# Causal attention: head pairs on the two 64-row halves, two bank pairs for keyed scores and a ring of three banks for the maxima

## The diff under test

Two heads now form a pair whose operands lie on the two 64-row halves of one query tile and one key tile: 48 rows of one head from row 0, 48 rows of the other from row 64, with the maxima as row 48 of each half. The zeroed key rows and their clearing are gone. The first pass issues a pair of matmuls into two banks of the ring of three; a pair shares one turn and one combining of row maxima. The second pass goes by query half (12 steps of at most 512 columns), issues a pair of matmuls into one of two bank pairs (banks 0 to 3), and ScalarE takes the exponential of both banks in one instruction; GpSimd masks both heads in one. Values follow two steps behind and share one bank instead of two. The quad loops are written out, and the interleaving is by columns.

```diff
-        KEYED, SCORE, ATT = 0, 3, 6
-        STEPS = 4 * NB
-        BLOCKS = (0, 4, 1, 5, 2, 6, 3, 7)
+        KEYED, SCORE, ATT = 0, 4, 7
+        ROWS, HALF = 3 * DH, P // 2
...
+        ITEMS = []
+        for q in range(QUADS):
+            for g in range(NPAIR):
+                for k in range(NPIECE):
+                    if k == 2 and (q or g):
+                        ITEMS.append(("turn", q - 1 + g, 1 - g, 0))
+                    ITEMS.append(("piece", q, g, k))
+        ITEMS.append(("turn", QUADS - 1, 1, 0))
...
+        STEPS = [(0, i) for i in range(4)] + [(1, i) for i in (0, 4, 1, 5, 2, 6, 3, 7)]
+        NSTEP = len(STEPS)
+        LAG = 2
...
+        AHEAD = 5
...
-                kst[a] = [sb(f"kst{a}{h}", [P, S], F32R, scope) for h in range(4)]
-            prob = sb("prob", [P, 8, S], F32, scope)
+                kst[a] = [sb(f"kst{a}{g}", [P, S], F32R, scope) for g in range(NPAIR)]
+            prob = sb("prob", [P, 3, 4, CH], F32, scope)
...
-                if later(s - 2):
-                    pe.wait_ge(max_ready, s - 2)
-                if kind == "piece":
-                    i, t0, _, cols, _ = PIECES[k]
-                    pe.matmul(ps[:, bank, 0:cols], qst[a][h // 2][0:96, i * P:(i + 1) * P],
-                              kst[a][h][0:96, t0:t0 + cols], start=True, stop=True).then_inc(score_ready, 1)
+            def score_bank(unit):
+                return SCORE + unit % 3
+            def pe_item(pe, n):
+                kind, q, g, k = ITEMS[n]
+                a, unit, end = q % 3, UNITS_BEFORE[n], UNITS_BEFORE[n + 1]
...
+                if end > 3:
+                    pe.wait_ge(max_ready, end - 3)
...
+                i, t0, keys, _ = PIECES[k]
+                cols = max(keys, 256)
+                for hh in range(2):
+                    rows = slice(HALF * hh, HALF * hh + ROWS)
+                    pe.matmul(ps[:, score_bank(unit + hh), 0:cols], qst[a][g][rows, i * P:(i + 1) * P],
+                              kst[a][g][rows, t0:t0 + cols], start=True, stop=True).then_inc(score_ready, 1)
...
+                for hh in range(2):
+                    to = part_max[:, g, column + step * hh:column + step * hh + 1]
+                    dve.wait_ge(score_ready, unit + hh + 1)
+                    if diagonal:
+                        dve.tensor_tensor_reduce(junk[:, (unit + hh) % 3, 0:keys], ps[:, score_bank(unit + hh), 0:keys],
+                                                 causal_s[:, CH - keys:CH], 1.0, -3e38, ALU.add, ALU.max, to)\
+                           .then_inc(max_ready, 1)
+                    else:
+                        dve.tensor_reduce(to, ps[:, score_bank(unit + hh), 0:keys], AX.X, ALU.max).then_inc(max_ready, 1)
...
+                    def keyed(q, s, g):
+                        a, (half, i) = q % 3, STEPS[s]
+                        if s == 0:
+                            pe.wait_ge(negmax_loaded[g], 32 * (q + 1))
+                        at = NPAIR * (NSTEP * q + s) + g
+                        if at > 1:
+                            pe.wait_ge(prob_ready, at - 1)
+                        w = width(s)
+                        cols = max(w, 256)
+                        s0 = CH * (half + 1) - cols
+                        for hh in range(2):
+                            rows = slice(HALF * hh, HALF * hh + ROWS + 1)
+                            ins = pe.matmul(ps[:, KEYED + 2 * g + hh, 0:cols], kst[a][g][rows, i * P:(i + 1) * P],
+                                            qst[a][g][rows, s0:s0 + cols], start=True, stop=True)
+                        ins.then_inc(keyed_ready, 1)
...
+                            for g in range(NPAIR):
+                                keyed(q, s, g)
+                                for n in range(cuts[NPAIR * s + g], cuts[NPAIR * s + g + 1]):
+                                    pe_item(pe, n)
+                            if s >= LAG:
+                                values(q, s - LAG)
+                            elif q:
+                                values(q - 1, NSTEP + s - LAG)
...
+                        act.activation(prob[:, s % 3, 2 * g:2 * g + 2, 0:w],
+                                       ps[:, KEYED + 2 * g:KEYED + 2 * g + 2, skip:skip + w], ACT.Exp, scale=SCALE)\
+                           .then_inc(prob_ready, 1)
...
+                            pool.affine_select(out=block_, in_=block_, compare_op=ALU.is_ge, fill=0.0, base=0,
+                                               pattern=[[0, 2], [1, P]], channel_multiplier=-1).then_inc(masked_ready, 1)
```

More of the change, by code:

```diff
@@ L344, in build_program @@
             if w <= CH:
-                PIECES.append((i, 0, w, max(w, 256), True))
+                PIECES.append((i, 0, w, True))
             else:
                 first = 384 if w == 640 else CH
[L348 to L368, removed]
+                PIECES.append((i, 0, first, False))
+                PIECES.append((i, first, w - first, True))
+        NPAIR = 2
+        ITEMS = []
@@ new lines, in build_program @@
+        for q in range(QUADS):
[5 more added lines that the diff above has]
+        ITEMS.append(("turn", QUADS - 1, 1, 0))
+        UNITS_BEFORE = [sum(2 if kind == "piece" else 1 for kind, *_ in ITEMS[:n]) for n in range(len(ITEMS) + 1)]
+        FIRST_OF = [ITEMS.index(("piece", q, 0, 0)) for q in range(QUADS)]
@@ new lines, in build_program, with width @@
+        TURN_AT = {(q, g): n for n, (kind, q, g, _) in enumerate(ITEMS) if kind == "turn"}
+        STEPS = [(0, i) for i in range(4)] + [(1, i) for i in (0, 4, 1, 5, 2, 6, 3, 7)]
+        NSTEP = len(STEPS)
+        LAG = 2
+        def width(s):
+            half, i = STEPS[s]
+            return CH - max(0, i - 4 * half) * P
+        DIAGONAL = [i >= 4 * half for half, i in STEPS]
+        MASKS_BEFORE = [NPAIR * sum(DIAGONAL[:s]) for s in range(NSTEP + 1)]
+        NMASK = MASKS_BEFORE[NSTEP]
@@ new lines, in build_program, with items_after @@
+        LAST_STEP = (3, NSTEP - 1)
+        AHEAD = 5
+        def items_after(q):
+            start = min(len(ITEMS), FIRST_OF[q + 1] + AHEAD) if q + 1 < QUADS else len(ITEMS)
+            end = min(len(ITEMS), FIRST_OF[q + 2] + AHEAD) if q + 2 < QUADS else len(ITEMS)
+            total, at, cuts = 2 * sum(width(s) for s in range(NSTEP)), 0, [start]
+            for s in range(NSTEP):
+                for _ in range(NPAIR):
+                    at += width(s)
+                    cuts.append(start + (end - start) * at // total)
+            return cuts
@@ L369, in build_program @@
         qst, kst, vq = [None] * 3, [None] * 3, [None] * 3
         with ExitStack() as scope:
-            def queries(a):
-                qst[a] = [sb(f"qst{a}{g}", [P, S], F32R, scope) for g in range(2)]
-            def keys(a):
-                kst[a] = [sb(f"kst{a}{h}", [P, S], F32R, scope) for h in range(4)]
-            def value_rows(a):
+            for a in (1, 2, 0):
+                qst[a] = [sb(f"qst{a}{g}", [P, S], F32R, scope) for g in range(NPAIR)]
+                kst[a] = [sb(f"kst{a}{g}", [P, S], F32R, scope) for g in range(NPAIR)]
@@ L482, in reciprocal, with load_ones @@
                 dve.reciprocal(rec[:], sums[:]).then_inc(rec_ready, 1)
[L486 to L497, removed]
+            def load_ones(sp, a):
+                for g in range(NPAIR):
+                    for hh in range(2):
+                        r = HALF * hh + ROWS
+                        sp.dma_start(kst[a][g][r:r + 1, :].bitcast(F32), ones_d[:]).then_inc(k_loaded[a], 16)
@@ L499, in load_quad @@
             def load_quad(sp, q, a):
                 b, u = q // 4, q % 4
[L502 to L514, removed]
+                for g in range(NPAIR):
+                    for hh in range(2):
+                        f = 64 * u + 32 * g + DH * hh
+                        for n, part in enumerate((0, 1, 0)):
+                            r = HALF * hh + DH * n
+                            sp.dma_start(qst[a][g][r:r + DH, :].bitcast(F32).rearrange("r (u t) -> r u t", u=2),
+                                         qk_d[part, 0, bass.ds(2 * b, 2), bass.ds(f, DH), :]
+                                         .rearrange("u r t -> r u t")).then_inc(q_loaded[a], 16)
+                        for n, part in enumerate((0, 0, 1)):
+                            r = HALF * hh + DH * n
+                            sp.dma_start(kst[a][g][r:r + DH, :].bitcast(F32).rearrange("r (u t) -> r u t", u=2),
+                                         qk_d[part, 1, bass.ds(2 * b, 2), bass.ds(f, DH), :]
+                                         .rearrange("u r t -> r u t")).then_inc(k_loaded[a], 16)
@@ new lines, in score_bank @@
+            def score_bank(unit):
[3 more added lines that the diff above has]
+                a, unit, end = q % 3, UNITS_BEFORE[n], UNITS_BEFORE[n + 1]
+                if kind == "piece" and g == 0 and k == 0:
+                    pe.wait_ge(q_loaded[a], 16 * 12 * (q // 3 + 1))
```

(204 more changed lines are left out.)

163 lines of the change are left out of this document (42 added, 121 removed).

## The program it belongs to

```python
B, S, E = x.shape                      # 4, 1024, 256
D = E // 16                            # 16 features a head
q, k, v = ((x @ W + b).reshape(B, S, 16, D) for W, b in ((Wq, bq), (Wk, bk), (Wv, bv)))
q, k = _apply_rope(q, cos, sin), _apply_rope(k, cos, sin)
scores = jnp.einsum('bshd,bthd->bhst', q, k) / jnp.sqrt(D)
scores = jnp.where(causal, -jnp.inf, scores)
attn = jax.nn.softmax(scores, axis=-1)
out = jnp.einsum('bhst,bthd->bshd', attn, v).reshape(B, S, E) @ Wo + bo
...
x = x + 0.5 * ffn(layernorm(x))
x = x + attention(layernorm(x))
x = x + 0.5 * ffn(layernorm(x))
```

## The kernel as it stood

| What | Value |
|---|---|
| Median of 3 runs | 1332.43 us (1331.84 to 1336.34) |
| Profiled execution | 1330.6 us from the first to the last instruction |
| Busy over the span: TensorE matmul / its weight load | 1227.3 us (92%) / 884.2 us (66%) |
| Busy over the span: VectorE / ScalarE / GpSimd | 837.8 (63%) / 586.1 (44%) / 517.5 us (39%) |
| Mean granted TensorE clock over the span | 0.964 of full speed |

### One profiled run, no edit

One profiled execution on the slowest core, in us unless ns is written; L12 is line 12 of the kernel. 1 busy time (PEld: TensorE's weight loads), 2 busy tenths in 40 slices (PEclk: granted clock), 3 DMA queues, 4 the chain that ended last, 5 costly groups with the idle time before them and its releaser, 6 DMA issues. The chain is left out here.

```text
span 1330.6 us, 26776 instructions
## 1 busy us (share of the span) xinstructions
PE 1227.3 (92%) x6992; PEld 884.2 (66%) x6992; DVE 837.8 (63%) x2229; ACT 586.1 (44%) x1200; POOL 517.5 (39%) x1057
## 2 busy tenths in 40 slices
PE   5899999999975999999999999999978999999998
PEld 4787887887874555555555455555535888888887
DVE  6567666766656877777777777777713445434441
ACT  4233333333321266666656556666644223333322
POOL 2464565555454122222222222222233355444433
PEclk9999999999996699999999989989978999999999
DMA  5013403312337112322222222232021212122000
GB/s 178 20 45 127 143 32 110 142 62 80 126 127 223 35 39 74 73 73 74 72 72 73 72 74 73 73 73 73 10 71 44 64 32 63 63 63 63 32 16 16
DMA packets 85657, 98.94 MB, mean 74 GB/s; under 512 B 16428, under 2 KB 52012, under 8 KB 85576
## 3 DMA queue, kind: packets, MB, share of 16 engines
q1 hardware_dynamic: 85576, 98.08, 24.5%
HBM read 59.48 MB, written 38.03 MB: 73 GB/s over the span
## 5 line engine op out<-in xcount | busy, mean ns | idle before, releaser
L1101 ACT ACTIVATE prob<-ps 128x512 f32<-128x512 f32 (+5 forms) x768 | 327.7, 501 | 209.3 <-PE ps L1035 208.0
L556 DVE CUSTOM_DVE_ANT_0 junk<-ps,causal_s 128x256 f32<-128x256 f32 (+3 forms) x512 | 253.1, 504 | 96.8 <-PE ps L535 88.2
L1035 PE MATMUL ps<-qst,kst 97*128 97x512 f32 (+9 forms) x768 | 291.4, 397 | 11.6 <-ACT prob L1101 8.2
L1168 POOL TENSOR_SCALAR_AFFINE_SELECT prob<-prob 128x128 f32<-128x128 f32 x512 | 148.7, 292 | 392.5 <-ACT prob L1101 387.2
L535 PE MATMUL ps<-kst,qst 96*128 96x512 f32 (+2 forms) x768 | 279.5, 387 | 17.9 <-DVE part_max L556 6.4
L1035 PEld LDWEIGHTS ps<-qst,kst 97*128 97x128 f32 (+1 forms) x768 | 146.5, 193 | 167.3 <-ACT prob L1101 128.2
L267 POOL TENSOR_TENSOR hl<-hid,hh 128x512 fp32r<-128x512 f32 x128 | 167.8, 1321 | 221.2 <-ACT hh L221 220.2
L183 PE MATMUL ps<-xh,w_h 128*128 128x512 f32 x512 | 206.2, 403 | 12.4 <-DVE hid L245 8.7
L184 PE MATMUL ps<-xl,w_h 128*128 128x512 f32 x512 | 204.5, 399 | 0.0
L185 PE MATMUL ps<-xh,w_l 128*128 128x512 f32 x512 | 204.2, 399 | 0.0
L535 PEld LDWEIGHTS ps<-kst,qst 96*128 96x128 f32 x768 | 151.9, 200 | 61.8 <-DVE part_max L556 23.2
(11 more groups left out here) (101 smaller groups left out, 1446.2 us busy)
## 6 DMA issues: line engine op xcount, KB each, us to landing
qst<-qk_scratch SPq DMA_DIRECT2D x96, 128.0 KB, 2.8
kst<-qk_scratch SPq DMA_DIRECT2D x192, 64.0 KB
qk_scratch<-rope_h SPq DMA_DIRECT2D x32, 256.0 KB, 2.1
qk_scratch<-rope_l SPq DMA_DIRECT2D x32, 256.0 KB, 2.0
v_scratch<-vaug SPq DMA_DIRECT2D x8, 1024.0 KB, 4.5
vq<-v_scratch SPq DMA_DIRECT2D x16, 512.0 KB, 4.2
xin<-x SPq DMA_DIRECT2D x8, 512.0 KB, 3.9
x_scratch<-xo SPq DMA_DIRECT2D x8, 512.0 KB, 3.3
```

Of the source, the lines that this page charges most:

```text
L556: dve.tensor_tensor_reduce(junk[:, ring, 0:keys], ps[:, bank, 0:keys], causal_s[:, CH - keys:CH], 1.0, -3e38, ALU.add, ALU.max, to).then_i ...
L1035: pe.matmul(ps[:, KEYED + at % 3, 0:cols], lhs, qst[a][h // 2][0:rows_used, s0:s0 + cols], start=True, stop=True).then_inc(keyed_ready, 1)
L1101: act.activation(prob[:, 4 * (step % 2) + h, b * cols:(b + 1) * cols], ps[:, KEYED + at % 3, skip:skip + cols], ACT.Exp, scale=SCALE)\
L1168: pool.affine_select(out=block_, in_=block_, compare_op=ALU.is_ge, fill=0.0, base=0, pattern=[[1, P]], channel_multiplier=-1).then_inc(mas ...
```

## Expected

No engine was full: TensorE's fixed order, coupled to ScalarE and VectorE, was the bound, with VectorE taking over after the change. Fifteen quads at 28.5 instead of 34.6 us save 91 us, giving 1241 us, range 1200 to 1292.

## Timing with the edit

Slower: a run takes 9.1% more time than it did.

The changed kernel takes 1463.37 us (median of 3 runs, 1444.75 to 1474.82) against 1332.43 us before: slower, with a ratio of 1.0907 (95% interval 1.0808 to 1.1006). The ratio is taken over undisturbed runs, so it is not the quotient of the two medians. The profiled execution spans 1443.0 us.

The account below looks back on a forecast made before the run.

Parts of the forecast that it names:

- Pairs run together on the row halves: Attention's score matmuls: two on the row halves run together, halving the streaming of both score passes; no profile row showed it.
- VectorE becomes the bound, unfed for 2.8 us a quad: Attention: VectorE's work falls from 26.5 to 25.7 us a quad; with 2.8 us unfed, a quad takes 28.5 us.
- TensorE falls to the low clock: Rival in attention: a quad takes 36 us, adding 21 us, 1353 us in all; chance of slower 0.09.
- a sparser TensorE: Reason given for the low-clock rival: TensorE with less work drops its clock, as the opening showed with 0.81 granted.
- The opening hardly changes: Start of attention, where only maxima run: VectorE, busy 82 of 100 us, was to stay about the same.
- forecast gain of 91 us: Attention: fifteen quads, each falling from 34.6 to 28.5 us, save 91 us.

## Looking back

### Why the prediction was wrong

The kernel was forecast at 1241 us, faster, and took 1463.37 us, slower. **The main cause is TensorE's granted clock, which fell from 0.98 to 0.65 of full speed in attention (520 to 880 us), because the score matmuls put half as many rows to work over time: each contracts 48 rows instead of 96, and a pair runs in about the time of one.** With 63 instead of 48 rows in each half, the same instructions, waits and columns in the loop ran at 0.95 and took 1336.47 us, 1.0022 of the kernel before. The ratio of the change was 1.0907, so about 0.088 of its 0.091 loss is the clock. That the rows do it without any pairs shows the other way round: the kernel before, with its score matmuls cut to 48 and 49 rows, ran at 0.51 and took 1643.7 us.

- **Pairs run together on the row halves: right.** Two matmuls of 64 rows and 512 columns took 0.49 us together, where one of 98 rows took 0.468 us before. The Trainium skill's page "TensorEngine Tiling (Array Packing)", section "Key Properties", says that different tiles can load weights and multiply in parallel. The trace agrees with 0.49 us for the two matmuls and 0.19 us for their two weight loads, as long as one took before.
- **"VectorE becomes the bound, unfed for 2.8 us a quad": this term of the forecast failed.** A quad is four heads, a sixteenth of attention, and was to take 28.5 us: 25.7 of VectorE's work and 2.8 in which it waits. It took 42.7 us, of which VectorE was busy 25.9 and unfed 16.8. The work was sized well; the waiting was not, for the clock above all.
- **"TensorE falls to the low clock" was priced as an unlikely rival: it failed in its chance and its size.** All that makes the kernel slower was given 9%, with a quad of 36 us and 1353 us in all. At the low level eight value matmuls of 512 columns took 1.93 us instead of 1.06, and since all of TensorE's work stands in one order, VectorE and ScalarE waited for it: VectorE was busy 218.6 of 360 us against 273.0 before.
- **The reason given for that rival, a sparser TensorE, was wrong too.** With score matmuls cut to 48 rows in the old kernel, and nothing else changed, TensorE was busy 356 of 360 us, its clock was 0.51, and the kernel took 1643.7 us. With both heads of a pair on the same half, one after the other, it was busy 351 us at 0.50. With every pair issued twice it was busy 309 us, at 0.98, and with 63 rows only 282 us, at 0.95. The Trainium skill's page "TensorE: Matmul & The Clock Gate", part 1 ("What's actually happening"), says the gate is set by how busy TensorE has been recently. Busy time as this trace shows it does not tell it, and the measurement decides.
- **The gain was not there at the high clock either.** With 63 rows VectorE's work was 25.1 us a quad (266.3 us over 170 / 16 = 10.6 quads). But a quad took 33.9 us, 34.9 before and not 28.5: VectorE stood idle 93.7 of 360 us, where it had been 87.0 before, 8.8 us a quad instead of 2.8. From the first exponential to the last attention took 554.3 us, 556.7 before. When each matmul of a pair waited only for its own bank, that gave 9 us at that clock (1327.17 us), in the opening and not in the steady loop: from 520 to 880 us VectorE was busy 258.4 us. The timeline shows VectorE waiting while TensorE runs a value burst of 1.06 us and a keyed pair ahead of the next scores. That this order is the rest of the missing gain is read from the trace: no run that reorders it was made. A rival stands untested beside it: a ring of three banks may be too short for pairs, since the weight loads of the score pairs waited 102.8 us for VectorE from 520 to 880 us, against 22.1 in the kernel before. No run had a longer ring.
- **"The opening hardly changes": wrong, but small.** From 420 to 520 us VectorE was busy 68.1 us instead of 82.3, and the first exponential started at 463.0 us instead of 455.3. With the 48 rows kept and each matmul waiting only for its own bank it started at 454.6 us, so in the opening the joint wait is the cost.

So the forecast gain of 91 us did not arrive at either clock. The change lost 131 us, of which 63 rows brought back 127, medians compared.

### What to carry to other kernels

Before packing small matmuls side by side, look at the granted clock of the stretch and at the rows that the change leaves at work: here the useful work was the same, and filling idle rows with ones, at no added instruction in the loop, was worth 127 us of the medians. A faster matmul pays only if the engine it feeds stops waiting; when several kinds of work stand in one engine's order and the ring between them holds three banks, the trace here suggests summing the longest run of other work between two feeds, not the busy time. A rival that the trace already shows in one stretch deserves more than a tenth: in the kernel before, the clock was 0.56 from 420 to 463 us, while the first pass ran almost alone.

### What the runs showed of the hardware that was not expected

- A TensorE that the profile shows 99% busy ran at the low clock (0.51, with score matmuls of 48 and 49 rows), and one shown 78% busy at 0.95 (pairs of 63 and 64 rows, 282 of 360 us). The busy share did not tell the clock.
- One matmul with weights of zeros, 64 rows by 512 columns, ahead of nearly every first-pass pair left the clock at 0.71 and 0.72 and the time at 1455.06 us; every pair issued twice brought it to 0.98. Whether that is the zeros or the amount was not tested. In the kernel before, half of the 96 key rows of each score matmul are zeros, and the clock was 0.98.
- VectorE and ScalarE kept their speed when the clock fell: VectorE's reduction of 512 columns took 685 ns at 0.67 and 688 ns at 0.98, ScalarE's exponential of 1024 columns 1022 ns at 0.67 and 1023 ns at 0.95. Weight loads of 128 columns for the first pass took 252 ns with pairs of 48 rows at 0.67 and 190 ns with pairs of 63 rows at 0.95 (all from 520 to 820 us).
